# A residual stream kept in SBUF, set-up merged into the first sending stage, and result rows added in attention's loop

**Trace summary.** The page is one execution under the profiler, slowest core; times in us unless marked ns, Lnnn a source line. Parts: engine busy times, 40 slices in busy tenths (PEclk is TensorE's granted clock), DMA queues, the critical chain, the costliest instruction groups (busy, mean ns, idle before and its releaser), DMA issues. The chain is left out here.

```text
span 1910.6 us, 26280 instructions
## 1 busy us (share of the span) xinstructions
PE 1385.7 (73%) x8134; PEld 781.4 (41%) x8134; DVE 1402.0 (73%) x2707; ACT 1104.1 (58%) x1685; POOL 878.1 (46%) x982
## 2 busy tenths in 40 slices
PE   0588838888027888888888888888827886688850
PEld 0466626666012333333333333333206664566630
DVE  3587838888338888888888888888636786688852
ACT  1465526666014777777777777776716563466640
POOL 0477727777362323222232332221124777377764
PEclk9999969999557999999999999999967898899985
DMA  8011147776361111111111111111030112676637
GB/s 292 37 52 52 51 147 224 225 225 197 121 213 47 53 53 53 50 45 53 53 53 52 47 31 42 53 47 48 13 133 31 51 52 84 195 223 224 222 122 264
DMA packets 85562, 202.22 MB, mean 106 GB/s; under 512 B 21136, under 2 KB 22768, under 8 KB 85104
## 3 DMA queue, kind: packets, MB, share of 16 engines
q1 hardware_dynamic: 60896, 160.55, 25.4%
q0 software_dynamic: 22272, 38.87, 6.0%
q10 hardware_dynamic: 2256, 1.13, 0.3%
HBM read 117.61 MB, written 63.68 MB: 95 GB/s over the span
## 5 line engine op out<-in xcount | busy, mean ns | idle before, releaser
L1553 DVE TENSOR_REDUCE attn_neg_max<-attn_p_score 128x2 f32<-128x1024 f32 x512 | 623.5, 1223 | 129.0 <-PE attn_p_score L1296 126.9
L1423 ACT ACTIVATE attn_exps<-attn_p_score 128x1024 f32<-128x1024 f32 x512 | 520.1, 1025 | 215.1 <-PE attn_p_score L1282 213.2
L958 POOL DMA_INDIRECT results<-own_y,own_to_row x312 | 312.2, 1001 | 149.7 <-issue 103.9
L625 POOL DMA_INDIRECT rows<-send_rows,send_slots x256 | 264.8, 1034 | 115.0 <-issue 77.2
L1296 PE MATMUL attn_p_score<-k_pack,q_pack 32*128 32x512 f32 x1024 | 259.8, 506 | 53.0 <-ACT attn_exps L1423 36.1
L1313 PE MATMUL attn_p_o<-attn_exps,values 128*32 128x512 f32 x2048 | 276.3, 611 | 8.5 <-ACT attn_o_raw L1429 3.4
L1282 PE MATMUL attn_p_score<-q_pack,k_pack 32*128 32x512 f32 x1024 | 251.9, 501 | 1.5 <-DVE attn_neg_max L1553 1.5
L1282 PEld LDWEIGHTS attn_p_score<-q_pack,k_pack 32*128 32x128 f32 x1024 | 94.5, 184 | 264.7 <-issue 236.8
L1500 POOL DMA_DIRECT2D q_pack<-attn_max_rows x128 | 74.4, 583 | 240.1 <-ACT attn_max_rows L1417 240.1
L1296 PEld LDWEIGHTS attn_p_score<-k_pack,q_pack 32*128 32x128 f32 x1024 | 95.8, 185 | 107.7 <-ACT attn_exps L1423 90.4
L568 ACT ACTIVATE send_rows<-mid,send_shift,send_rstd 128x128 f32<-128x128 f32 x128 | 52.3, 481 | 111.6 <-DVE send_shift L652 78.2
(11 more groups left out here) (259 smaller groups left out, 3068.9 us busy)
## 6 DMA issues: line engine op xcount, KB each, us to landing
own_own<-own_weights SPq DMA_DIRECT2D x78, 640.0 KB, 4.1
own_rows<-rows SPq DMA_DIRECT2D x78, 264.0 KB, 3.6
sum_both<-results SPq DMA_DIRECT2D x32, 512.0 KB, 4.9
q_pack<-attn_q_high SPq DMA_DIRECT2D x32, 256.0 KB
k_pack<-attn_k_high SPq DMA_DIRECT2D x32, 256.0 KB
own_weights<-weights_pack SPq DMA_DIRECT2D x1, 5120.0 KB, 14.1
results<-own_y,own_to_row POOLq DMA_INDIRECT x312, 3.3
rows<-in_pad SPq DMA_DIRECT2D x16, 264.0 KB, 3.5
```

Of the source, the lines that this page charges most:

```text
L625: nc.gpsimd.indirect_dma_start(queue.rows, bass.IndirectOffsetOnAxis(ap=g.slots[j % XRING][:, choice, t:t + 1], axis=0), rows[j % XRING][: ...
L958: nc.gpsimd.indirect_dma_start(queue.results, bass.IndirectOffsetOnAxis(ap=to_row[i % 4][:, t:t + 1], axis=0), y[i % 3][:, t, :], None).th ...
L1423: nc.scalar.activation(exps[n % len(exps)][:], score_bank("exp", b, n)[:], ACT.Exp, scale=inv_sqrt)\
L1553: V.tensor_reduce(neg_max[g % 2][:, j:j + 2, t], score_bank("max", b, n)[:], AX.X, ALU.max, negate=True).then_inc(max_read, 1)
```

**Starting point.**

- median of the timed runs: 1915.53 us
- profiled execution, own time / span: 1912.43 us / 1910.6 us
- busy: PE, DVE, ACT, POOL: 1385.7, 1402.0, 1104.1, 878.1 us
- set-up: 0 to 34.4 us
- sending 1: x load begins, first scatter, experts' first load: 34.38, 82.21, 261.45 us
- collecting 1: 500.5 to 571 us
- attention's first score, last store issued: 571.1, about 1400 us
- sending 2: x load begins, first scatter: 1402.96, 1450.60 us
- collecting 2: about 1870 us to the end

**Task.**

```python
def ffn(h):                                  # 8 experts, the top 2 of each token
    scores = softmax(h @ gate_w.T)
    topk_w, topk_i = top_k(scores, 2)
    topk_w = topk_w / (topk_w.sum(-1) + 1e-20) * 2.5
    g = silu(einsum('td,edf->etf', h, w_gate)) * einsum('td,edf->etf', h, w_up)     # F = 176
    y = einsum('te,etd->td', combine, einsum('etf,efd->etd', g, w_down))
    return y + (silu(h @ sw_gate) * (h @ sw_up)) @ sw_down                          # shared, 352

x = x + 0.5 * ffn(layernorm(x))
x = x + attention(layernorm(x))              # 16 heads of 8, softmax, output projection and bias
x = x + 0.5 * ffn(layernorm(x))
```

**Modification.** The residual lives in one SBUF buffer, `stream`, from the first load to the last store; `after_ffn` and `after_attn` in DRAM are gone. The set-up has no block of its own: its loads and splits are steps of sending 1 (the shared weights first, then one tile per step). Both sending stages take the norm per pair of batches, three pairs ahead, and make the experts' block table within the loop. The router's weights carry the factor 0.5, so that collecting is two plain adds. Collecting 1 becomes `attention_start`, which adds only the first three batches; the others are added on GpSimd in attention's loop. Attention's buffers are filled at the start of experts 1. Sending 1 and experts 1 now have a clean-up of semaphores each, where they had one together. Collecting 2 has a ring of 8 loads and stores from ScalarE's queue.

```diff
 # sending
+            def norm(j):
+                here = slice(j * NT2, (j + 1) * NT2)
...
+                if start:
+                    start.x_loaded(dve, j)
+                for t in range(NT2):
+                    last = V.bn_stats(stats[:, j * NT2 + t, :], mid[:, j * NT2 + t, :])
...
+            def root(j):
+                here = slice(j * NT2, (j + 1) * NT2)
+                pool.wait_ge(var_ready, j + 1)
+                nc.gpsimd.tensor_tensor(moment["rstd"][:, here], moment["var_eps"][:, here], w.minus_half[:], ALU.pow)\
+                    .then_inc(rstd_ready, 1)
+
+            if start:
+                start.clear(pool)
+            for j in range(AHEAD):
+                root(j)
             for j in range(NPAIR):
+                if j > 0 and j + AHEAD - 1 < NPAIR:
+                    root(j + AHEAD - 1)
                 pool.wait_ge(rows_ready, j + 1)
...
+            if start:
+                start.load_weights(act)
             for j in range(-2, NPAIR + 1):
                 for s in range(2 * STILES):
                     n = 2 * STILES * j + s
+                    if start:
+                        start.high(act, n)
...
+            norm(0)
+            shift(0)
+            if start:
+                start.masks(dve)
             V.memset(g.so_far[:], 0.0).then_inc(so_far_ready, 1)
-            norm_all()
...
+                    if start:
+                        start.low(dve, n)
...
+                    if s == 2 and shared_pair(j + 3):
+                        norm(j + 3)
+                    if s == 4 and shared_pair(j + 3):
+                        shift(j + 3)
+                    if (j, s) == (NPAIR - 1, 1):
+                        block_table()
 # Setup, the steps of the splits
+    def which(self, n):
+        if n == -2 * STILES:
+            return range(0, self.OWN)
+        return [i for i in (self.OWN + n,) if n >= 0 and i < len(self.splits)]
 # experts
+            for buffer, value in fills:
+                V.memset(buffer, value).then_inc(filled, 1)
             x_low(0)
 # attention's front
+    def load_both(self, sp, b):
+        need(sp, self.collected, b.count(1, -1))
+        sp.dma_start(self.both[b.par][:], self.results[b.k]).then_inc(self.both_loaded[b.par], 16)
+
+    def collect(self, eng, add, b):
+        eng.wait_ge(self.both_loaded[b.par], b.half(16, 16))
+        add(self.x_of(b), self.x_of(b), self.both[b.par][:, :, 0, :], ALU.add).then_inc(self.half_added, 1)
+        eng.wait_ge(self.half_added, b.count(1, 1))
+        add(self.x_of(b), self.x_of(b), self.both[b.par][:, :, 1, :], ALU.add).then_inc(self.collected, 1)
 # attention_start, VectorE
+            front.collect(dve, nc.vector.tensor_tensor, begin)
+            norm_stats(begin)
+            norm_var(begin)
+            front.collect(dve, nc.vector.tensor_tensor, second)
+            norm_stats(second)
+            norm_var(second)
+            front.values(dve, bank, begin, 3)
+            front.collect(dve, nc.vector.tensor_tensor, third)
 # attention
-                if there(b, 2):
-                    front.load_in(sp, b.step(2))
-                load_res(b)
+                if there(b.step(3)):
+                    front.load_both(sp, b.step(3))
+                need(sp, exp_tile, b.count(PAIRS))
...
-                if not is_first:
-                    store(a, uses(b, "out") + 1)
...
                 if there(e):
                     front.operand_low(pool, e, "k")
+                if there(b.step(3)):
+                    front.collect(pool, G.tensor_tensor, b.step(3))
...
-                V.tensor_tensor(x_out[b.par][:], p_x[:].rearrange("p (t d) -> p t d", d=D), x_bias[:],
+                V.tensor_tensor(front.x_of(b), p_x[:].rearrange("p (t d) -> p t d", d=D), front.x_of(b),
 # collecting 2
-        RING = 3
+        RING = 8
 # program
+        stream = ctx.enter_context(nc.sbuf_tensor("stream", [P, TOKENS, D], F32))
...
             with nc.cleanup_on_exit():
-                dispatch(nc, "send1", w, x, mid, queue)
-                experts(nc, "own1", w, queue)
+                with ExitStack() as begin:
+                    start = Setup(nc, begin, w, dram, weights, stream)
+                    dispatch(nc, "send1", w, stream, queues[0], start)
             w.attention_buffers(nc, first)
-            front = AttentionFront(nc, first, w, after_ffn)
-            collect(nc, "sum1", w, mid, queue, after_ffn, front)
-            attention(nc, w, front, after_ffn, after_attn)
+            front = AttentionFront(nc, first, w, stream, results[0])
+            with nc.cleanup_on_exit():
+                experts(nc, "own1", w, queues[0], w.fills())
+            attention_start(nc, w, front)
+            attention(nc, w, front)
```

More of the change, by code:

```diff
@@ L96, in every_batch @@
         batch(Turn(0, k), k == 0, k == NB - 1)
-def setup(nc, dram, w, weights):
-    with ExitStack() as ctx:
-        sb = lambda name, shape, dt=F32: ctx.enter_context(nc.sbuf_tensor(name, shape, dt))
[L105 to L115, removed]
-            "pack_cleared", "high_done", "low_done", "pack_stored"))
-        block = ctx.enter_context(nc.Block())
-        last = swidth(STILES - 1)
[L119 to L199, removed]
@@ L209, in __init__, with statistics @@
         self.var_eps, self.rstd = sb("var_eps", [P, NT]), sb("rstd", [P, NT])
-def statistics(nc, dve, x_in, n, x_in_loaded, stats_done, var_ready, applied, steps_applied):
+def statistics(nc, dve, x_of, n, collected, stats_done, var_ready, applied, steps_applied):
     V = nc.vector
@@ L217, in norm_stats @@
     def norm_stats(b):
-        dve.wait_ge(x_in_loaded[b.par], b.half(16, 16))
+        dve.wait_ge(collected, b.count(1, 1))
         for t in range(NT):
-            last = V.bn_stats(n.stats[:, t, :], x_in[b.par][:, t, :])
+            last = V.bn_stats(n.stats[:, t, :], x_of(b)[:, t, :])
         last.then_inc(stats_done, 1)
@@ L250, in __init__ @@
         pair = lambda make, n, *a: [make(f"{n}{i}", *a) for i in range(2)]
-        self.x_in = pair(sb, "x_in", [P, NT, D])
+        self.stream, self.both = stream, pair(sb, "both", [P, NT, 2, D])
         self.centred, self.xn = sb("centred", [P, NT, D]), sb("xn", [P, NT, D])
@@ L383, in __init__, with dispatch @@
         self.slots = [sb(f"slots{i}", [P, 2, NT2], U32) for i in range(XRING)]
-def dispatch(nc, name, w, src, mid, queue):
-    LAG = 2
+def dispatch(nc, name, w, mid, queue, start=None):
+    LAG, AHEAD = 2, 3
     with ExitStack() as ctx:
@@ L421, in dispatch @@
         p_turn, p_route = pb("p_turn"), pb("p_route")
-        x_loaded = ring(sem, "x_loaded", NPAIR)
-        moved = sem("moved")
+        moved, measured = sem("moved"), sem("measured")
         var_ready, rstd_ready, shift_ready = sem("var_ready"), sem("rstd_ready"), sem("shift_ready")
@@ L445, in _ @@
         def _(sp):
-            for k in range(NB):
-                sp.dma_start(mid[:, k * NT:(k + 1) * NT, :], src_b[k]).then_inc(x_loaded[k // 2], 16)
+            if start:
+                start.load(sp)
             sp.dma_start(queue.rows[E * CAP:E * CAP + SPARE * BLK, :], queue.pad[E * BLK:(E + SPARE) * BLK, :]).then_inc(padded, 16)
+            if start:
+                start.store_pack(sp)
             sp.wait_ge(table_ready, 1)
@@ L455, in _ @@
                 sp.wait_ge(scattered[i], SCATTERS * 16 * len(range(i, NPAIR, XRING)))
+            if start:
+                start.wait_stored(sp)
         @block.tensor
@@ L518, in rank, with count @@
                                  start=False, stop=True).then_inc(ranked, 1)
+            def count():
+                pe.wait_ge(so_far_ready, NPAIR + 1)
+                nc.tensor.matmul(p_route[:, 0:E], w.ones[:], g.so_far[:], start=True, stop=True).then_inc(counted, 1)
+            if start:
+                start.constants_loaded(pe)
             for j in range(-2, NPAIR + 1):
@@ L522, in _ @@
                     n = 2 * STILES * j + s
+                    if start and n == 0:
+                        start.shared_ready(pe)
                     if shared_pair(j):
@@ L538, in _ @@
                         rank(j + 1)
-            pe.wait_ge(so_far_ready, NPAIR + 1)
-            nc.tensor.matmul(p_route[:, 0:E], w.ones[:], g.so_far[:], start=True, stop=True).then_inc(counted, 1)
+                    if (j, s) == (NPAIR - 1, 0):
+                        count()
         @block.scalar
@@ new lines, in _ @@
+            STEPS = 3
+            def norm(j):
+                here = slice(j * NT2, (j + 1) * NT2)
+                m = {n: a[:, here] for n, a in moment.items()}
+                if start:
+                    start.x_loaded(dve, j)
+                for t in range(NT2):
+                    last = V.bn_stats(stats[:, j * NT2 + t, :], mid[:, j * NT2 + t, :])
+                last.then_inc(measured, 1)
+                even_mean, even_m2, odd_mean, odd_m2 = (stats[:, here, i] for i in (1, 2, 4, 5))
+                dve.wait_ge(measured, j * STEPS + 1)
```

(223 more changed lines are left out.)

248 lines of the change are left out of this document (131 added, 117 removed).

**Predicted.** The prediction took GpSimd's scatters to bound the sending stages, so the first scatter's start counted. Its terms, -30 +7 +7 -32 -13 -3, summed to -64 us, so about 1851 us, in a range of 1822 to 1880.

**Effect.** New time over old: 0.9697, so faster.

The kernel went from 1915.53 to 1857.48 us: a ratio of 0.9697, with a 95% interval of 0.9620 to 0.9774. The profiled execution took 1860.42 us with a span of 1858.6 us, 52.0 us less than the span before (the medians differ by 58.1 us; the profiled execution was the slower of the two after the change).

| stage, from and to | before, us | after, us | difference | forecast |
|---|---|---|---|---|
| set-up and sending 1, to the experts' first load | 261.45 | 242.08 | -19.4 | -30 +7 (clean-up) |
| experts 1, to the first load of their results | 239.0 | 245.2 | +6.2 | +7 |
| ahead of attention, to attention's first maximum | 71.5 | 37.2 | -34.3 | -32 |
| attention, to its last residual | 827.9 | 837.2 | +9.4 | 0 |
| sending 2, to the experts' first load | 228.6 | 222.9 | -5.7 | -13 |

A forecast was written before the change was run, and what follows sets the result against it.

The forecast's parts named there:

- the second sending stage: Sending 2: about -25 us before its first scatter, about 12 us given back in its loop, net -13 us.
- the stage ahead of attention: Between experts and attention: 70.5 us before, summing all 16 batches through DRAM and starting with the fills; forecast -32 us.
- the chain of two batches: Ahead of attention: load, adds, statistics, norm, turn, projections and packing for two batches add up to about 38 us.
- the sums are free in attention: Attention: two extra GpSimd adds per batch (2.5 us) fit beside 216 us of work in 794 us; no change.
- The feared way to a slower kernel: Attention: GpSimd work delays packing maxima, TensorE stalls some 6 us in 16 batches (+96 us), about 1947 us; slower: 0.03.
- The early start of the first sending stage: Sending 1: normalised rows at about 15 us instead of 63.81, first scatter about 38 instead of 82.21; net -30 us.
- The loop was to give back about 15 us: Sending 1's loop: five GpSimd powers, about 2 us each, and about 5 us waiting for VectorE's splits of experts' weights.
- This step of the forecast: Sending stages: a pair of batches takes about 21.4 us on GpSimd against some 18 us on VectorE; GpSimd's scatters bind.
- The additional clean-up: Between sending and experts: an extra clean-up costs about 7 us.
- The fills: Start of experts 1: eight fills, 13 us together, delay the first expert block by about 7 us.
- Attention was to stay the same: Attention: no change forecast, despite two extra GpSimd adds per batch.
- The last stage was to gain 3 us: Last stage: already at 280 GB/s and a DMA share of 0.82, so a deeper ring brings about -3 us.

**Why the total came out as forecast, and which terms did not.**

The forecast was 1851 us, in a range of 1822 to 1880 us, and 1857.48 us was measured. That the total came so close is in part luck: terms missed in both directions. Against their forecasts, attention (9.4 us), the second sending stage (7.3 us) and the first one (3.6 us) came out longer, the last stage (6.6 us) and the stage ahead of attention (2.3 us) shorter.

**The main cause of the gain is the stage ahead of attention**, which fell from 71.5 to 37.2 us. It had loaded and summed all 16 batches through DRAM before attention could begin; now it does three, and GpSimd does the others within attention. With the thirteen put back into the stage it took 63.2 us, 26.0 us more, and the kernel 1873.24 us, 15.8 us more; in that execution sending 1 and attention were 4.0 and 5.1 us shorter. The forecast added up the chain of two batches to 38 us, and this held. So did the claim that the sums are free in attention: batches follow one another every 50.38 us with them and every 50.37 us without. The feared way to a slower kernel, TensorE stalling for some 6 us in each batch behind these sums, did not come about.

**The early start of the first sending stage was right, its price was not.** The first normalised rows were forecast at 15 us and came at 20.28 us; the first scatter was forecast at 38 us instead of 82.21 us, and came at 41.30 us. The loop was to give back about 15 us of it (five powers on GpSimd, and a wait for the weights' splits); it gave back 25.2 us. In the second sending stage 24.3 us were gained ahead of the first scatter (50.8 to 26.5 us after the last residual), and the loop gave back 21.5 us where 12 were forecast. This step of the forecast failed: it summed GpSimd's work and VectorE's work per pair and took the longer, as if the two could run past each other. They can't. VectorE waits at a pair's shift for the power, the power stands behind 16 scatters, and the next scatters wait for slots that VectorE makes after the shift. The trace shows 4.13 us of one wait and 3.09 us of the other in one pair, and 26.27 us per pair. Over the first stage's loop the five powers take 8.4 us and the five waits for slots 16.5 us. The Trainium skill, in "PSUM — Partial Sum Buffer", section "Engine vs sequencer instructions", says that the queues of ScalarE, VectorE and GpSimd are strictly first in, first out. This trace agrees: the slots, at 94.96 us, need nothing of the shift at 92.36 us, and still come after it. With the shift moved behind the slots and nothing else changed, a pair took 23.16 us, the two stretches of scatters fell by 17.0 and 16.4 us, and the kernel took 1822.02 us. The loops then gave back 8.2 and 5.1 us; of the wait for the splits, priced at 5 us, no more than one wait of 1.24 us for slots was to be seen there. With the shift where the change put it, the second sending stage gained almost nothing up to its last scatter (24.3 us less 21.5 us); the rest of its 5.7 us lies behind the last scatter, from which the experts' first load is 4.7 us away instead of 7.6 us.

**The additional clean-up was priced at 7 us and cannot have cost that.** From the last scatter to the experts' first load it is 5.4 us in all in the first stage, which has a clean-up there, and 4.7 us in the second, which has none. What it cost by itself no run isolates: in the kernel before, with a clean-up in neither place, the same pauses were 9.1 and 7.6 us.

**The fills were sized rightly**: experts 1 became 6.2 us longer for a forecast of 7 us. The fills take 13 us from the experts' first load on, and VectorE turns to the first block 12.7 us after that load, where before it had waited until 4.8 us after it; no run took the fills out again.

**Attention was to stay the same and took 9.4 us longer.** The added sums are not the cause. With the same attention code, sums included, it took 837.2 us in the changed kernel's profiled execution and 827.5 us in that of the kernel with the shift moved. In the first the granted clock of TensorE rose from 0.50 to 1.00 49 us after attention's first matmul; in the second it rose 27 us after it, as in the kernel before, which had 27 us and 827.9 us. By the end of the first batch 6.5 us of the difference are there; 3.0 us more come in the last batch, in which the clock sank earlier. The Trainium skill, "TensorE: Matmul & The Clock Gate", section "What's actually happening", names two levels, 1.2 and 2.4 GHz, which are the granted clocks of 0.50 and 1.00 here. An attempt to raise the clock ahead of attention with 62 more matmuls lost it again before attention began, so that the clock makes the difference fits these traces and is not shown by a run of its own. Whether the change makes a late rise likelier stays open: of the five executions profiled after it, one rose at 27 us, the other four at 46 to 49 us. Executions of one kernel seem to differ in this. The kernel with the shift moved took 1813.79 us in the profiled execution, at a mean clock of 0.927, and 1821.2 to 1823.2 us in four others, at 0.922 to 0.923; the kernel before took 1909.93 us once at 0.914, the mean clock of its profiled execution, and 1913.5 to 1920.8 us six times, at 0.906 to 0.911. So the 9.4 us may compare an early rise with a late one, and not the two kernels.

**The last stage was to gain 3 us and gained 9.6 us.** The forecast took a DMA share of 0.82 at 280 GB/s for a limit. It was the share that three buffers allow: with eight, the same stage ran at 0.91 and 353 GB/s. With three again and the stores left on their own queue, it ran at 0.83 and 292 GB/s and took 43.1 us, and GpSimd waited 13 times for a load instead of once.

**What to carry to other kernels.**

When a change gives two in-order engines steps of each other's work, draw the ring: which wait stands in front of what the other engine needs next. A step that is needed late, placed ahead of one that is needed at once, may cost more than its own length: 0.17 us of work in the wrong place cost 3.1 us per pair here. And before calling a stage bound by bandwidth, look for waits on loads and try deeper buffering: the last stage's DMA share rose from 0.82 to 0.91.

**What was unexpected of the hardware.**

TensorE was busy for 8.6 us and more of each 10 us and still granted half its clock for some 29 us, the last part of 49 us at attention's start; in another execution of the same attention code the half clock lasted 27 us, and the first batch was done 6.5 us earlier. GpSimd's power costs about 0.16 us per column of 128 rows, an estimate from 1.67 us for 8 columns and 10.59 us for 64.
